# Two stacked graph-attention layers: the last block of rows finished in two halves

**Profile.** The page is one execution under the profiler, slowest core; times in us unless marked ns, Lnnn a source line. Parts: engine busy times, 40 slices in busy tenths (PEclk is TensorE's granted clock), DMA queues, the critical chain, the costliest instruction groups (busy, mean ns, idle before and its releaser), DMA issues.

```text
span 520.8 us, 4951 instructions
## 1 busy us (share of the span) xinstructions
PE 494.4 (95%) x1437; PEld 239.6 (46%) x1437; DVE 429.4 (82%) x867; ACT 235.0 (45%) x418; POOL 127.7 (25%) x100
## 2 busy tenths in 40 slices
PE   5889999999999999999999989999999999999990
PEld 4434454544445445555444434444444444444440
DVE  4879787899868898698977999899979999799323
ACT  3777666667866777766761121023102200113133
POOL 0399990004101140012300143013101120031111
PEclk9789999999999999999999999999999999999996
DMA  8999798889979899888630000101010001001100
GB/s 308 385 386 380 253 318 317 258 282 300 336 255 299 284 309 308 279 285 272 215 115 7 21 0 21 41 1 40 20 60 1 20 21 40 2 0 40 40 20 21
DMA packets 43976, 85.42 MB, mean 164 GB/s; under 512 B 3049, under 2 KB 3374, under 8 KB 43950
## 3 DMA queue, kind: packets, MB, share of 16 engines
q1 hardware_dynamic: 39504, 76.56, 43.6%
q10 hardware_dynamic: 4446, 8.56, 4.5%
HBM read 80.87 MB, written 4.23 MB: 163 GB/s over the span
## 4 chain that ended last, share of the span: by engine, by line
PE 88%; DVE 6%; DMA 2%; ACT 1%; issue 1%; POOL 0%; ACTq 0%; POOLq 0%; DVEq 0%
PE acc L1034 79%; PE turned L962 5%; DVE weights L776 3%; DMA adj_in<-in_adj_dram 2%; PE misc L1065 1%; DVE mask_t L686 1%; ACT mask L484 1%; PE misc L1053 1%; DMA mask_t<-in_L_gnn_b_dram 1%; DVE rows L807 0%; DVE agg L842 0%; DVE rows L799 0%; PE acc L989 0%; DVE stats L816 0%; ACT adj_in L558 0%
## 5 line engine op out<-in xcount | busy, mean ns | idle before, releaser
L1034 PE MATMUL acc<-weights,values 128*128 128x512 f32 x736 | 332.3, 596 | 1.5 <-DVE weights L776 1.5
L776 DVE SCALAR_TENSOR_TENSOR weights<-r_rows,factor_t,mask_t 128x1024 f32<-128x1024 f32 x184 | 237.0, 1320 | 38.6 <-PE acc L1034 35.7
L1034 PEld LDWEIGHTS acc<-weights,values 128*128 128x128 f32 x736 | 134.3, 191 | 145.2 <-issue 135.8
L484 ACT ACTIVATE mask<-adj_in 128x1024 fp8e4<-128x1024 int32 x128 | 128.4, 1048 | 6.8 <-DMA adj_in<-in_adj_dram 6.8
L1034 PE MATMUL acc<-mask_t,values 128*128 128x512 f32 x272 | 119.0, 592 | 0.0
L776 DVE SCALAR_TENSOR_TENSOR mask_t<-r_rows,factor_t,mask_t 128x1024 f32<-128x1024 f32 x68 | 88.5, 1349 | 3.9 <-PE acc L1034 3.9
L429 POOL TENSOR_TENSOR rstd<-variance,half_neg 128x4 f32<-128x4 f32 x16 | 28.7, 1794 | 218.5 <-DVE variance L829 179.9
L1034 PEld LDWEIGHTS acc<-mask_t,values 128*128 128x128 f32 x272 | 51.4, 190 | 63.1 <-issue 59.1
L492 ACT ACTIVATE mask_t<-turned 128x512 f32<-128x512 f32 x64 | 38.1, 595 | 69.3 <-PE turned L962 66.6
L962 PEld LDWEIGHTS turned<-ident,mask 128*128 128x128 f32 x256 | 32.5, 143 | 36.9 <-issue 32.3
L558 ACT ACTIVATE adj_in<-adj_in,shift_n,rstd 128x128 f32<-128x128 f32 x32 | 13.2, 482 | 78.6 <-DVE shift_n L833 78.6
(11 more groups left out here) (135 smaller groups left out, 209.0 us busy)
## 6 DMA issues: line engine op xcount, KB each, us to landing
adj_in<-in_adj_dram SPq DMA_DIRECT2D x128, 512.0 KB, 4.4
mask_t<-in_L_gnn_inlayer_dram SPq DMA_DIRECT2D x8, 256.0 KB, 5.1
mask_t<-in_x_dram SPq DMA_DIRECT2D x4, 512.0 KB, 10.1
r_rows<-r_dram ACTq DMA_DIRECT2D x4, 512.0 KB, 5.8
rows<-in_x_dram ACTq DMA_DIRECT2D x8, 256.0 KB, 3.5
x_dram<-rows ACTq DMA_DIRECT2D x8, 256.0 KB, 3.6
adj_in<-x_dram SPq DMA_DIRECT2D x8, 256.0 KB, 2.7
out_dram<-adj_in ACTq DMA_DIRECT2D x8, 256.0 KB, 2.0
```

The costliest lines, as they stand in the source:

```text
L484: A.activation(mask[:, n % 2, h * 2 * BLOCK:(h + 1) * 2 * BLOCK], flat(adj_in[:, n % SLOTS, 2 * h:2 * h + 2, :]), ACT.Relu, scale=BIG, sat ...
L776: V.scalar_tensor_tensor(place_of(n), r_rows[:, seg % 2, :], factor_t[layer][:, jt:jt + 1], mask_bytes(g, q, k, 0, GROUP), ALU.max, ALU.mu ...
L1034: ins = mm(acc[seg % 2][b][:, :], values[:, jt, :], place_of(n)[:, b * BLOCK:(b + 1) * BLOCK], start=jt == 0, stop=jt == TILES - 1)
```

**Timings so far.**

| what | value |
|---|---|
| time, median of 3 runs | 522.97 us (521.89 to 523.05) |
| profiled execution: time, span | 522.56 us, 520.8 us |
| PE busy (TensorE matmul) | 494.4 us, 95% of the span |
| DVE busy (VectorE) | 429.4 us, 82% |
| ACT busy (ScalarE) | 235.0 us, 45% |
| POOL busy (GpSimd) | 127.7 us, 25% |
| chain that ended last, by engine | PE 88%, DVE 6%, DMA 2%, ACT 1% |

**Task.**

```python
def layer1(inp, adj, W, a):                    # N = 4096, D = 128
    h = inp @ W
    s1, s2 = h @ a[:128, 0], h @ a[128:, 0]
    e = leaky_relu(s1[:, None] + s2[None, :], 0.2)
    att = softmax(where(adj > 0, e, -1e12), axis=1)
    return elu(att @ h)

x = layernorm(x + layer0(x, ...))
x = layernorm(x + layer1(x, adj, W, a))        # (x - mean) / sqrt(var + 1e-5)
```

**Change tried.** The last block no longer passes through the common functions. Its accumulator is copied to `agg` in two pieces of 256 columns, projected by two matmuls into each of two PSUM tiles, divided, passed through Relu and Exp, added to the residual and summed in two halves of 256 rows, with a semaphore count for each half; ScalarE does Relu and Exp of the first half and then of the second. The row moments, the power and the shift are taken once for all four tiles. VectorE normalises tiles 1 to 3, ScalarE tile 0. ScalarE issues the store of tile 0, SyncE that of tiles 1 to 3, and the final waits are fitted to this. The other blocks are handled as before. The declarations of the nine new semaphores are left out of the diff.

```diff
@@ -381,8 +390,11 @@
                 sp.wait_ge(normed_stored[k], 16 * (BLOCKS // 2))
             sp.wait_ge(r_stored[0], 16)
             sp.wait_ge(r_stored[1], 16 * GROUPS)
-            for k in range(2):
-                sp.wait_ge(out_stored[k], 16 * (BLOCKS // 2))
+            sp.wait_ge(last_normed, 1)
+            sp.dma_start(out_v[BLOCKS - 1][:, D:K * D], flat(rows1[1][:, 1:K, :])).then_inc(last_stored, 16)
+            sp.wait_ge(out_stored[0], 16 * (BLOCKS // 2))
+            sp.wait_ge(out_stored[1], 16 * (BLOCKS // 2 - 1))
+            sp.wait_ge(last_stored, 16 * 2)
 
         @block.gpsimd
         def _(pool):
@@ -451,9 +463,15 @@
                 if e == BLOCKS - 4:
                     pool.wait_ge(mask_made, 2 * CHUNKS)
                     G.memset(ones1, 1.0).then_inc(ones1_made, 1)
-            for e in range(BLOCKS, ALL):
+            for e in range(BLOCKS, ALL - 1):
                 add_resid(e - BLOCKS)
                 make_rstd(e)
+            pool.wait_ge(resid1_loaded[1], 16 * (BLOCKS // 2))
+            for h in range(2):
+                pool.wait_ge(last_relu_made, h + 1)
+                piece = relu_pos[1][:, h * BLOCK // 2:(h + 1) * BLOCK // 2]
+                G.tensor_tensor(piece, piece, flat(rows1[1][:, 2 * h:2 * h + 2, :]), ALU.add).then_inc(last_added, 1)
+            make_rstd(ALL - 1)
 
         @block.scalar
         def _(act):
@@ -659,13 +677,32 @@
                     ins = A.activation(elu_exp[par][:, piece], raw[par][:, piece], ACT.Exp, scale=recip[:, s:s + 1])
                 ins.then_inc(elu_exp_made, 1)
 
-            for e in range(BLOCKS, ALL):
-                if e % 2 == 0 or e == ALL - 1:
+            for e in range(BLOCKS, ALL - 1):
+                if e % 2 == 0:
                     keep_agg(e)
                     if e < ALL - 2:
                         keep_agg(e + 1)
                 elu_parts(e - BLOCKS)
                 normalise(e)
+
+
+            act.wait_ge(products_done, done_block(ALL - 1))
+            act.wait_ge(agg_turned, ALL - 1)
+            for h in range(2):
+                piece = slice(h * BLOCK // 2, (h + 1) * BLOCK // 2)
+                A.activation(agg[:, piece], acc[LAST % 2][1][:, piece], ACT.Copy).then_inc(last_kept, 1)
+            act.wait_ge(y_made, BLOCKS - 2)
+            for h in range(2):
+                act.wait_ge(last_num_made, h + 1)
+                for func, to, made in ((ACT.Relu, relu_pos[1], last_relu_made), (ACT.Exp, elu_exp[1], last_exp_made)):
+                    for s in (2 * h, 2 * h + 1):
+                        ins = A.activation(to[:, s * D:(s + 1) * D], raw[1][:, s * D:(s + 1) * D], func, scale=recip[:, s:s + 1])
+                    ins.then_inc(made, 1)
+            act.wait_ge(shift_n_made, ALL)
+            A.activation(rows1[1][:, 0, :], rows1[1][:, 0, :], ACT.Identity, bias=shift_n[:, 0:1],
+                         scale=rstd[:, 0:1]).then_inc(normed_made, 1)
+            act.wait_ge(normed_made, ALL)
+            act.dma_start(out_v[BLOCKS - 1][:, 0:D], rows1[1][:, 0, :]).then_inc(last_stored, 16)
 
         @block.vector
         def _(dve):
@@ -815,6 +852,9 @@
                 for s in range(K):
                     ins = V.bn_stats(stats[:, s, :], tiles[:, s, :])
                 ins.then_inc(stats_made, 1)
+                moments_of_stats(e)
+
+            def moments_of_stats(e):
                 if e >= 1:
                     dve.wait_ge(shift_n_made, e)
                 dve.wait_ge(stats_made, e + 1)
@@ -927,10 +967,40 @@
                             sum_elu(e - BLOCKS)
                         if jt == first + 10 * b + 9:
                             shift_rows(e)
-            for e in (ALL - 2, ALL - 1):
-                divide_rows(e - BLOCKS)
-                sum_elu(e - BLOCKS)
-                shift_rows(e)
+            divide_rows(BLOCKS - 2)
+            sum_elu(BLOCKS - 2)
+            shift_rows(ALL - 2)
+
+
+            dve.wait_ge(relu_pos_made, BLOCKS - 1)
+            for h in range(2):
+                cols = slice(2 * h, 2 * h + 2)
+                got = misc[h][:, 0:2 * PW].rearrange("p (s c) -> p s c", c=PW)
+                dve.wait_ge(last_projected, h + 1)
+                V.tensor_scalar(empty[:, cols], got[:, :, D], 0.0, None, ALU.is_equal).then_inc(empty_made, 1)
+                dve.wait_ge(empty_made, ALL + h)
+                V.scalar_tensor_tensor(den[:, cols], empty[:, cols], float(N), got[:, :, D], ALU.mult, ALU.add).then_inc(den_made, 1)
+                for s in range(2):
+                    V.scalar_tensor_tensor(raw[1][:, (2 * h + s) * D:(2 * h + s + 1) * D], mean_row[:, :], empty[:, 2 * h + s:2 * h + s + 1],
+                                           got[:, s, 0:D], ALU.mult, ALU.add)
+                dve.wait_ge(den_made, ALL + h)
+                V.reciprocal(recip[:, cols], den[:, cols]).then_inc(last_num_made, 1)
+            for h in range(2):
+                piece = slice(h * BLOCK // 2, (h + 1) * BLOCK // 2)
+                dve.wait_ge(last_exp_made, h + 1)
+                dve.wait_ge(last_added, h + 1)
+                V.scalar_tensor_tensor(flat(rows1[1][:, 2 * h:2 * h + 2, :]), elu_exp[1][:, piece], 1.0, relu_pos[1][:, piece],
+                                       ALU.min, ALU.add).then_inc(last_y_made, 1)
+                dve.wait_ge(last_y_made, h + 1)
+                for s in (2 * h, 2 * h + 1):
+                    ins = V.bn_stats(stats[:, s, :], rows1[1][:, s, :])
+            ins.then_inc(stats_made, 1)
+            moments_of_stats(ALL - 1)
+            shift_rows(ALL - 1)
+            dve.wait_ge(shift_n_made, ALL)
+            for s in range(1, K):
+                ins = V.tensor_scalar(rows1[1][:, s, :], rows1[1][:, s, :], rstd[:, s:s + 1], shift_n[:, s:s + 1], ALU.mult, ALU.add)
+            ins.then_inc(last_normed, 1)
 
         @block.tensor
         def _(pe):
@@ -1123,7 +1193,13 @@
                     project_agg(ALL - 3)
                 if i == LAST_ORDER.index((TILES - 1, 0)) + 2:
                     project_agg(ALL - 2)
-            project_agg(ALL - 1)
+            pe.wait_ge(num_made, ALL - 1)
+            for h in range(2):
+                pe.wait_ge(last_kept, h + 1)
+                for s in range(2):
+                    ins = mm(misc[h][:, s * PW:(s + 1) * PW], agg[:, (2 * h + s) * P:(2 * h + s + 1) * P], project[:, :],
+                             start=True, stop=True)
+                ins.then_inc(last_projected, 1)
 
 
 # ---- launch: one core; inputs and output as the reference has them ----
```

More of the change, by code:

```diff
@@ L258, in gat_resnorm_pair_kernel @@
         ones1_made = sem("ones1_made")
+        last_kept = sem("last_kept")
+        last_projected = sem("last_projected")
+        last_num_made = sem("last_num_made")
+        last_relu_made = sem("last_relu_made")
+        last_exp_made = sem("last_exp_made")
+        last_added = sem("last_added")
+        last_y_made = sem("last_y_made")
+        last_normed = sem("last_normed")
+        last_stored = sem("last_stored")
         CONSTS = 4
```

**Outcome.** Run time stayed within half a per cent, down by 0.49%.

| what | before | after |
|---|---|---|
| median of 8 runs each, us | 522.39 (521.23 to 523.05) | 519.94 (517.68 to 520.49) |
| ratio of the times, 95% interval | | 0.9951 (0.9935 to 0.9967) |
| profiled execution: span, us | 520.8 | 518.5 |
| start of the last eviction, us | 506.30 | 506.98 |
| tail: from there to the end of the span, us | 14.50 | 11.52 |

The kernel is faster by 0.49%: the ratio's interval makes that 1.7 to 3.4 us. In the two traces all of the gain lies in the tail, which is 2.98 us shorter; the part before it is 0.68 us longer in this execution. That difference is there in full by 60 us, far ahead of any changed step, as told further down.

What follows compares the result with a forecast made beforehand. The tail after the last matrix product was taken as a chain of engines waiting on each other, ScalarE's eight pieces remaining the path. Gains of 2.4 + 0.65 = 3.05 us gave 522.97 - 3.05 = 519.9 us, range 518.8 to 521.4.

Steps and rivals of the forecast that it cites:

- elu starts 1.3 us earlier: Last block's tail: half eviction, projection and division let ScalarE's Relu and Exp start some 1.3 us earlier, at 508.5.
- ScalarE's eight pieces remain the path: Last block's elu: ScalarE's eight Relu and Exp pieces need about 2.5 us together; the second half's division hides behind them.
- the statistics of a half cost 0.9 us instead of 1.6: Last block's tail, behind the second half's add: summing and taking statistics of one half costs 0.9 us instead of 1.6.
- the total of 2.4 us at this point: Tail up to complete statistics: reached near 512.1 us rather than 514.52, so 2.4 us won by the halves.
- VectorE's three tiles take 1.0 us: Last block's normalisation: VectorE's three tiles beside ScalarE's one take about 1.0 us instead of 1.65, 0.65 us won.
- the two terms: The tail's two predicted gains: 2.4 us until the statistics are complete and 0.65 us in the normalisation.
- The way to slower: Tail: halves cost as much as wholes, SyncE's store takes 4.4 us instead of 2.0; 524.7 us; chance of slower 0.03.

**Why the prediction was right.**

The forecast was a tail shorter by 3.05 us and 519.9 us in all. Measured were 519.94 us, against 522.39 for the kernel before in the same measurement, ratio 0.9951 (0.9935 to 0.9967), and a tail of 11.52 us instead of 14.50: 2.98 us less. That 519.9 was met so closely is in part luck. The forecast was subtracted from 522.97 us, the median of three runs, while the median of eight was 522.39; and the times fell by 2.6 us (by the ratio; 1.7 to 3.4), the tail by 2.98.

**The main cause.** Behind the last product the kernel is a chain of steps on TensorE, ScalarE, VectorE and GpSimd in which each engine waits for the one before it. Passing the last block along in two halves of 256 rows lets the engines overlap. With the halves alone the tail was 12.36 us instead of 14.50, 2.14 us less, and the time 0.9962 of before (0.9947 to 0.9977). With the normalisation shared between ScalarE and VectorE and the store split, and nothing else, the tail was 13.64 us, 0.86 us less. The two add up to 3.00 us, the whole.

**The step "elu starts 1.3 us earlier" was slightly too large.** Elu is ScalarE's four Relu and four Exp. It started 1.12 us earlier: from the last eviction's start to the first Relu it took 2.36 us instead of 3.48. The forecast gave the half eviction 0.4 us, the half projection 0.6 and the half division 1.05. The chain of waits (start us, duration us, what) shows what they took. Before the change:

```profile
506.30 0.60 ACT agg L552
506.90 0.04 issue
506.95 1.17 PE misc L1065 x8
508.12 0.02 issue
508.14 0.24 DVE empty L857 x2
```

After it:

```profile
506.98 0.39 ACT agg L693
507.38 0.14 issue
507.51 0.70 PE misc L1200 x4
508.21 0.03 issue
508.24 0.02 DVEq L979
508.26 0.05 issue
508.31 0.17 DVE empty L980
```

The half eviction took 0.39 us, as forecast, and the half division, from 508.31 to the first Relu at 509.34, 1.03 us (1.64 before). The half projection took 0.70, not 0.6. The two hand-offs between them, which the forecast left as they were, grew from 0.04 and 0.02 us to 0.14 and 0.10; why is not shown.

**The step "ScalarE's eight pieces remain the path" held.** With GpSimd's residual add left out of the last block, the tail became only 0.32 us shorter, and VectorE's sum of the second half started 0.03 us after the last Exp. The order Relu, Exp, Relu, Exp has a price: the last Relu ends 1.86 us after elu began (511.20 - 509.34; 1.27 before, when all four Relu came first). This order was in the forecast, which had the second half's Relu end near 510.45. It eats 0.59 of the 1.12 us, and the half add gives the same 0.59 back: from the last Relu's end to the end of the add it is 0.82 us instead of 1.41.

**The step "the statistics of a half cost 0.9 us instead of 1.6" held, but the total of 2.4 us at this point was 2.12.** Sum and statistics took 0.95 us behind the second add instead of 1.60. The rest of the forecast's 2.4 us was 1.26 us to the end of the add, which came out at 1.12, and 0.46 us between the add and the sum, which came out at 0.35. The forecast had subtracted 512.1 from the 514.52 us of before and so counted the 0.46 us as won without naming them, and it left out the 0.11 us that VectorE needs from the add's end to its own start. Nothing in it spoke for that gain: that 0.35 of it came was luck. In the kernel before, VectorE began the last sum 0.46 us after the add ended, and not 0.11 as in the kernels with halves that keep the add. The timeline of before, the sums of its last two blocks:

```profile
497.86 0.69 DVE L877 SCALAR_TENSOR_TENSOR adj_in<-adj_in 128x512 f32<-128x512 f32 x1 [2.83 <-POOL adj_in L444]
...
512.92 0.69 DVE L877 SCALAR_TENSOR_TENSOR adj_in<-adj_in 128x512 f32<-128x512 f32 x1 [3.18 <-POOL adj_in L444]
```

The adds ended at 497.75 and 512.46. With only the normalisation changed, the gap of 0.46 us is there too (512.73 to 513.19); with only the front in halves and the add and sum whole, it is 0.11. So about 0.35 of the 2.12 us came from a gap that went away, and 1.77 from overlap and shorter steps. No run moved the gap by itself, so its cause is not shown, but the traces point to the loading of VectorE's instructions. Counted through the trace with its semaphore waits, the late sum is VectorE's 960th record. In all six traces the 832nd record, 128 earlier, starts late too, in a block far from the change. Before the change it is `squares`, a small step of the row moments:

```profile
424.48 0.17 DVE L821 TENSOR_TENSOR mean_gap<-stats 128x4 f32<-128x4 f32 x1
424.87 0.17 DVE L822 TENSOR_TENSOR squares<-stats 128x4 f32<-128x4 f32 x1 [0.22 <-issue]
424.95 0.16 DVE L823 TENSOR_TENSOR mean_twice<-stats 128x4 f32<-128x4 f32 x1
```

A load of 8 KB on an instruction queue starts 0.67 us after each of these two late starts (425.54 and 513.59 us). In the changed kernel such a load starts at 509.95 us, and the 960th record is VectorE's wait for the first add, where it stands idle in any case. Not every 128th record starts late (the 448th does not). If this reading is right, the 0.35 us are owed to where the program's count of instructions falls, and not to the halves.

**The step "VectorE's three tiles take 1.0 us" was slightly too small a gain.** They took 0.86 us, against 1.65 for four tiles on ScalarE. From the start of normalising to the last store's issue it is 0.95 us instead of 1.67 (0.72 less), and from there to the end of the span 2.38 instead of 2.52 (0.14 less); together that is the 0.86 us of this part of the change. So the two terms missed in opposite directions, 2.12 instead of 2.4 and 0.86 instead of 0.65, and the sum came out at 2.98 instead of 3.05.

**The way to slower did not come.** The forecast's strongest rival assumed that halves cost as much as wholes, and that SyncE's store would take 4.4 us, like that queue's loads. A half took about 0.6 of its whole: the eviction 0.39 of 0.60 us, the division 1.03 of 1.64, the add 0.72 of 1.26, the sum with its statistics 0.95 of 1.60. SyncE's store of three tiles landed in 1.9 us, where one store of four took 2.0.

**The part before the tail.** The last eviction started at 506.30 us before the change and at 506.98 after it, as if the longer program had cost something. With parts of the change it started at 506.44, 506.56, 505.39 and 505.40, the last two in kernels with nearly all the new instructions. The traces show where these differences arise. One ScalarE operation, the same in all kernels, starts at 58.27 us before the change, at 58.94 after it, and at 58.38, 58.52, 57.34 and 57.35 in the four others: to within 0.03 us the differences of the last evictions are all there by then, and the 450 us between add nothing. From 24 to 60 us TensorE's mean granted clock was 0.99 and 1.00 of its upper level, 2.4 GHz, in the two kernels that are 0.9 us early, and 0.95 in the four others. Whether the longer program costs something in the first 60 us stays open: the mean span of the executions on record fell by 2.3 us (17 before, 8 after; standard error 0.4), somewhat less than the tail's 2.98.

One sentence of the Trainium skill, on the page "Perfetto Trace Analysis", section "Optimizing Scalar/DVE Operations", says that where ScalarE or VectorE aren't saturated but cause bubbles on other engines, breaking up instructions may let work be done sooner. The traces agree, by the 2.14 us of tail that the halves alone took off, of which 0.35 may be the gap.

**What to carry to other kernels.**

Behind the last product, where engines hand one block to each other, work in two halves shortened the chain here to about the longest engine's whole work plus the others' halves. Ask which engine that is (here ScalarE's eight pieces, 2.44 us), price each half at more than half its row (here about 0.6), and add something for each hand-off (here up to 0.14 us). When such a change is worth half a per cent, measure the stretch itself in the trace: a part worth 0.86 us was invisible in the times, and plain in the tail. Don't read the chain of waits alone for who sets a stretch: GpSimd's two adds, for which it printed 1.46 us, had 0.32 us on the path.

**What the runs showed of the hardware.**

- GpSimd's add of 128x512 float32 takes 2.04 us in the six blocks in which VectorE makes weights beside it, and 1.26 us in the last two, where VectorE waits. VectorE is held up too: four weight operations in a row take 4.87 us, and 5.85 us where the first of these adds runs beside them. A half of 128x256 took 0.72 us alone, and 0.74 us where its first 0.15 us (511.28 to 511.43) ran beside VectorE's first sum, which reads two operands from SBUF, and the rest beside its statistics. The page "SBUF — State Buffer" of the Trainium skill, section "🔬 SBUF: two separate sides", tells of a port pair that such VectorE operations and GpSimd lock against each other for a whole instruction. The 2.04 and 5.85 us fit waits of that kind; the 0.02 us of the short overlap show none, and when within its 0.42 us the sum reads, no trace tells.
- VectorE's two-scalar operation on 128x128 float32 in SBUF costs 0.34 us alone and 0.26 us for each one more behind it (three in 0.86 us); ScalarE's Identity with scale and bias on the same tile 0.49 us alone and about 0.39 for each more (four in 1.65 us).
- A wait that is over is not always a start: in the last block of the kernel before, the record of VectorE's wait for the add ends at 512.5 us, and the sum behind it starts at 512.92. This start and the late one at 424.87 us stand 128 VectorE records apart, and an 8 KB instruction load starts 0.67 us behind each.
